# Maxima from 64 stacked rows in two halves of the array, and parts moved in wide transfers

## The chip, the cores and the metric

The kernel runs on one core of a Trainium2 chip. The metric is the time of one execution on the device, in microseconds (us). Times below are from runs of the kernel before and from one profiled execution of it.

## The reference

The input x has 4 batches of 512 tokens with 256 features of 4 values each. Five layers follow one another; all but the first add to their input h and read it through a layer normalization (mean and variance over the 256 features).

```
h = einsum('bhid,oi,od->bho', x, weighted_sum, weight)      # token mixing
h = h + L0_attn(layernorm(h))      # attention over 1024 given keys and values, 16 heads of 16
h = h + L0_ffn(layernorm(h))       # dense layer 256 -> 1024 -> 256, binarized weights, gelu
h = h + L1_attn(layernorm(h))      # gated delta rule, a recurrence over the tokens
h = h + L1_ffn(layernorm(h))       # 8 experts, the likeliest one per token
```

The change touches the second layer and what feeds it. There q = relu(queries Wq + bq), k and v likewise from the keys and values; per head score = q k / 4, attn = softmax(score) over the 1024 keys, a = attn v. The result is laid out with the head's features outside the tokens before it is added to the queries, so that a row of 512 tokens of one feature spans two feature columns of 256.

## The kernel before, in words

**Front.** x comes transposed in four slices of 512 tokens, 2 MB each (`load_x`, three buffers); 16 tiles of 128 tokens are mixed by 16 products each (`mix`). Keys are projected in four units of 128 rows x 512 columns (`key_unit`), queries in eight, two per batch (`queries`), after normalization and a transpose of the batch's four tiles. Each unit is split into three bf16 parts that sum to the fp32 value: ScalarE writes the first part (`project_out`), GpSimd the rest (`take_first`), ScalarE the second part (`middle_out`), GpSimd the third (`take_second`) and then stores all three to DRAM in one transfer (`qk_parts`, feature rows outside). SyncE loads them back so that one head's 16 features lie on 16 partitions and the parts of all pairings that matter lie below one another: six blocks of 16 rows, parts 0, 1, 0, 1, 2, 0 for the keys (`kstk`) and 0, 0, 1, 1, 0, 2 for the queries (`qstk`, two batches deep, `load_queries`). One bf16 product over these 96 rows gives a score nearly in fp32. Rows 96 and 97 hold -1 for the keys and the maxima of the scores, in two bf16 parts, for the queries, so that the product over 98 rows is the score less its maximum.

**Maxima.** For each batch, head, quarter of the 512 tokens and half of the 1024 keys, `maximum(k)` makes a 128 x 512 block of scores from the 96 rows, 512 blocks in all, and VectorE reduces it to one maximum per token (`reduce_max`, with the constant `LEAD` = 48 of them made in the front, seven after each of the tiles 9 to 15, one between two products of `mix`). Four heads make a group m (16 groups, 32 blocks each); GpSimd splits the group's maxima (`pad_maxima`), TensorE transposes them (`turn_maxima`), ScalarE copies the row out (`maxima_row`) and SyncE takes it through DRAM into rows 96 and 97 of `qstk` (`store_maxima`). In the front the blocks rotate through two PSUM banks, in the loop through a ring of three.

**Attention loop.** 128 steps n: group m = n // 8, and one block of 128 keys for its four heads. A step issues the four maxima of a later group, the scores of four heads (two pairs, `scores(n, g)`), and the products with the values of the step before (`attend`, four 32-column products). ScalarE exponentiates. The order on TensorE is maximum, pair 0, maximum, pair 1, maximum, attend, maximum. At the end of a group SyncE takes the output and the row sums through DRAM (`move_quad`): VectorE inverts the sums at step 3 of the next group (`invert_sums`), and SyncE waits for that, stores them, loads them broadcast, and then comes to `store_maxima` of the next group. GpSimd multiplies and adds pairs of groups into h (`add_pair`), normalizes the tiles for the dense layer (`normal_tile`), and in groups 5 to 9 computes the signs of the dense weights in eight chunks (`binarize`). SyncE loads the query parts of batches 2 and 3 in groups 4 and 8, ahead of `move_quad`.

**Order.** Every engine's order is written out by hand; waits are semaphores. SyncE's transfers are one queue in order of issue; ScalarE issues none in this part, GpSimd only the stores of the parts.

Of the kernel before, what the change touches and what calls it, by code (L numbers as in the profile page):

```python
# [9 lines left out]
BF16 = mybir.dt.bfloat16  # L10
# [6 lines left out]
P = 128  # L17
# [20 lines left out]
LEAD = 48  # L38
# [8 lines left out]
def build(nc, a, out, stop):  # L47
    with ExitStack() as ctx:
# [185 lines left out]
        qk_parts = nc.dram_tensor("qk_parts", [3, D, NK + B * S], BF16, kind="Internal").ap()  # L234
# [207 lines left out]
        def max_of(k):  # L442

            head, qt, half = k // 8, k % 8 // 2, k % 2
            return head // NH, head % NH, qt, half
# [10 lines left out]
        def _(sp):  # L456
# [3 lines left out]
            def load_x(b):  # L460
# [13 lines left out]
            sp.dma_start(kstk[NPART:NROW].rearrange("p h (a n) -> p (h a) n", a=2),  # L474
                         mrow[0:2, 0].unsqueeze(1).broadcast_to([2, 2 * NH, S])).then_inc(d_load["q"], 16)
            load_x(1)
            load_x(2)

            order_k, order_q = (0, 1, 0, 1, 2, 0), (0, 0, 1, 1, 0, 2)
            sp.wait_ge(d_kpart, 64)  # L480
            for r, t in enumerate(order_k):
                sp.dma_start(kstk[r * DH:(r + 1) * DH], qk_parts[t, :, 0:NK].rearrange("(h d) n -> d h n", d=DH)).then_inc(d_kstk, 16)
            sp.wait_ge(mm_tok, 4)
            load_x(3)

            def load_queries(b):
                for r, t in enumerate(order_q):
                    sp.dma_start(qstk[r * DH:(r + 1) * DH, b % 2],
                                 qk_parts[t, :, NK + b * S:NK + (b + 1) * S].rearrange("(h d) n -> d h n", d=DH)
                                 ).then_inc(d_qstk[b], 16)  # L490

            sp.wait_ge(v_mm, KC)
            for b in range(2):
                for m in range(2):
                    sp.wait_ge(d_qpart[m], 16 * (b + 1))
                load_queries(b)

            def store_maxima(m):
# [4 lines left out]
                sp.wait_ge(d_mrow[m % 2], 32 * (m // 2) + 16)  # L503
                sp.dma_start(qstk[NPART:NROW, b % 2, 4 * q:4 * q + 4],
                             mx_dram[m % 2].rearrange("(i h) n -> i h n", i=2)).then_inc(d_mrow[m % 2], 16)

            store_maxima(0)
            sp.wait_ge(mm_tok, NT)
# [6 lines left out]
            def move_quad(m):  # L515

                sp.wait_ge(av_out, m + 1)
                sp.wait_ge(d_attc, 16 * m)
# [4 lines left out]
                i, half = divmod(m, 2)  # L523
                if i >= 2:
                    sp.wait_ge(at_add, i - 1)
                sp.dma_start(attc[64 * half:64 * half + 64, i % 2], heads[:, 0:DH].rearrange("c r n -> c r n")).then_inc(d_attc, 16)
                sp.wait_ge(rs_inv, m + 1)
                sp.wait_ge(d_rden, 16 * m)
                sp.dma_start(rr_dram[m % 2].rearrange("c (j k) -> (c j) k", k=16), rs[:, m % 2]).then_inc(d_av, 16)
                sp.wait_ge(d_av, 32 * m + 32)  # L530
                sp.dma_start(rden[64 * half:64 * half + 64, i % 2], rr_dram[m % 2].unsqueeze(1).broadcast_to([4, DH, S])).then_inc(d_rden, 16)

            for j in range(NQ + 1):
                if j in (4, 8):
                    b = j // 4 + 1
                    sp.wait_ge(st_mm, 16 * j)
                    for m in range(2):
                        sp.wait_ge(d_qpart[m], 16 * (b + 1))
# [52 lines left out]
        def _(pool):  # L591
# [21 lines left out]
            def normal_tile(stage, j, done):  # L613

                rstd_of(stage, j)
                pool.wait_ge(ln_rstd, stage * NT + j + 1)
                pool.tensor_scalar(xn[:, j, :], h_res[:, j, :], mv[:, j, 0:1], rstd[:, j:j + 1], ALU.subtract, ALU.mult).then_inc(done, 1)
# [10 lines left out]
            def take_second(u):  # L628
# [3 lines left out]
                pool.wait_ge(pj_split, u + 1)  # L632
                m = u % 2
                cols = (u // 2) * S
                pool.dma_start(qk_parts[:, m * P:(m + 1) * P, cols:cols + S].rearrange("t p n -> p t n"),
                               split_of(u)).then_inc(d_kpart if u < 4 else d_qpart[m], 16)

            def split_queries(b):
                take_first(4 + 2 * b)
                take_first(5 + 2 * b)  # L640
                take_second(4 + 2 * b)
                take_second(5 + 2 * b)
# [10 lines left out]
            def add_pair(i):  # L653

                pool.wait_ge(d_attc, 32 * (i + 1))
                pool.wait_ge(d_rden, 32 * (i + 1))
                pstep(pool.tensor_tensor(attc[:, i % 2], attc[:, i % 2], rden[:, i % 2], ALU.mult))
                row = h_res[:, 2 * i:2 * i + 2, :].rearrange("p f (s u) -> p f u s", u=2)
                pool.tensor_tensor(row, attc[:, i % 2].rearrange("p (f u s) -> p f u s", f=2, u=2), row, ALU.add).then_inc(at_add, 1)
# [26 lines left out]
            take_first(0)  # L686
            take_first(1)
            for u in range(4):
                take_second(u)
                if u < 2:  # L690
                    take_first(u + 2)
            for j in range(4):
                normal_tile(0, j, ln_out)
            split_queries(0)
            for j in range(4, 9):
                normal_tile(0, j, ln_out)
            split_queries(1)
            for j in range(9, 13):
                normal_tile(0, j, ln_out)
            split_queries(2)  # L700
            normal_tile(0, 13, ln_out)
            pad_maxima(0)
            for j in range(14, NT):
                normal_tile(0, j, ln_out)
            split_queries(3)
# [9 lines left out]
            for j in range(1, NQ + 2):  # L715
                if j >= 3 and j % 2:
                    i = (j - 3) // 2
                    for t in range(2 * i, 2 * i + 2):
                        normal_tile(1, t, ln1_out)
                if j + 1 < NQ:  # L720
                    pad_maxima(j + 1)
                if j >= 2 and j % 2 == 0 and j // 2 <= 2 * B:
                    add_pair(j // 2 - 1)
# [62 lines left out]
        def _(act):  # L786
# [3 lines left out]
            def project_out(u):  # L790
# [4 lines left out]
                if u >= 6:  # L795
                    act.wait_ge(d_qpart[u % 2], 16 * (u // 2 - 2))
# [5 lines left out]
            def middle_out(u):  # L802

                act.wait_ge(pj_rest, u + 1)
                act.copy(split_of(u)[:, 1], proj[:, u % 2]).then_inc(pj_mid, 1)

# [12 lines left out]
            def queries_out(b):  # L819
# [3 lines left out]
                project_out(4 + 2 * b)  # L823
                project_out(5 + 2 * b)
                middle_out(4 + 2 * b)
                middle_out(5 + 2 * b)

            def maxima_row(m):

                act.wait_ge(mx_mm, m + 1)  # L830
                if m >= 2:
                    act.wait_ge(d_mrow[m % 2], 32 * (m // 2))
# [4 lines left out]
            project_out(0)  # L837
            project_out(1)
            for u in range(4):
                middle_out(u)  # L840
                if u < 2:
                    project_out(u + 2)
# [11 lines left out]
            act.wait_ge(d_load["q"], 32)  # L854
# [1070 lines left out]
```

## Time and profile before

| | |
|---|---|
| median of 3 runs | 1514.72 us (1511.83 to 1520.32) |
| the profiled execution | 1520.0 us, its span 1518.2 us |
| TensorE busy (PE) | 1190.1 us, 78% of the span |
| VectorE busy (DVE) | 789.8 us, 52% |
| ScalarE busy (ACT) | 502.1 us, 33% |
| GpSimd busy (POOL) | 316.2 us, 21% |
| transfers | 129.23 MB, mean 85 GB/s |
| 512 reductions of the maxima (line 1524) | 322.8 us, 683 ns each |
| 512 products for the maxima (line 1076) | 184.3 us |
| 512 products for the scores (line 1135) | 153.8 us |

Busy times are sums over the whole span and cover stages with different limits. A duration of one instruction holds its pipeline's length too, so instructions that follow each other closely have starts nearer together than their durations say. PE is the matrix product, PEld the load of its weights, SPq SyncE's queue, whose rows are the issue of transfers and not the transfers.

### The profile page before, as it was taken

How to read it: one execution, taken by the hardware profiler on the slowest of the kernel's cores; microseconds unless marked ns; L12 is line 12 of the kernel's file. 1: busy time of each engine (PE TensorE's matmuls, PEld its weight loads, DVE VectorE, ACT ScalarE, POOL GpSimd, SP SyncE). 2: the span in 40 equal slices, each digit the busy share in tenths (PEclk: the TensorE clock that was granted, in tenths of full speed). 3: DMA queues.
4: the chain of work that ended last, by engine and by line, in shares of the span. 5: the costliest groups of instructions: out<-in, count | busy, mean ns of one | idle time of the engine just before them, and what ended most of it. 6: DMA issues, size and time to landing. Idle time of an engine off the chain costs nothing.

```text
span 1518.2 us, 33893 instructions
## 1 busy us (share of the span) xinstructions
PE 1190.1 (78%) x14742; PEld 745.9 (49%) x14742; DVE 789.8 (52%) x1653; ACT 502.1 (33%) x829; POOL 316.2 (21%) x403
## 2 busy tenths in 40 slices
PE   7778998999999999979456154755577559999991
PEld 5544322332323246645234143644455449999991
DVE  2155886797999203313887987366545601121212
ACT  2213776676777831123343011211111211111110
POOL 3535110465511121100211002022200220000004
PEclk9888999999999999979755555555556769999996
DMA  9972004004000020010000000000000189888853
GB/s 318 164 92 101 16 26 61 23 23 63 25 26 20 32 92 1 0 45 1 0 2 2 0 2 2 4 5 5 5 5 5 40 298 370 292 316 291 317 200 114
DMA packets 68709, 129.23 MB, mean 85 GB/s; under 512 B 9234, under 2 KB 47698, under 8 KB 62674
## 3 DMA queue, kind: packets, MB, share of 16 engines
q1 hardware_dynamic: 64930, 115.14, 26.0%
q0 software_dynamic: 3632, 11.93, 2.3%
q8 instruction: 116, 1.90, 0.5%
q14 instruction: 31, 0.25, 0.1%
HBM read 107.60 MB, written 19.40 MB: 84 GB/s over the span
## 4 chain that ended last, share of the span: by engine, by line
PE 64%; DVE 16%; issue 7%; DMA 5%; ACT 4%; POOL 3%; SPq 0%; POOLq 0%; DVEq 0%; ACTq 0%
PE ps L1463 11%; PE ps L1076 7%; PE ps L1148 7%; PE ps L1135 6%; PE ps L1474 5%; PE ps L1239 4%; PE ps L1202 4%; PE ps L1213 4%; DVE arena L1684 3%; PE ps L1088 2%; PE ps L1362 2%; PE ps L1394 2%; DVE arena L1686 2%; DMA av_dram<-arena 2%; DVE arena L1524 1%
## 5 line engine op out<-in xcount | busy, mean ns | idle before, releaser
L1524 DVE TENSOR_REDUCE arena<-ps 128x1 f32<-128x512 f32 x512 | 322.8, 683 | 81.1 <-PE ps L1076 79.8
L864 ACT ACTIVATE arena<-ps 128x1024 f32<-128x1024 f32 x256 | 248.1, 1021 | 89.8 <-PE ps L1135 89.6
L1076 PE MATMUL ps<-arena 96*128 96x512 bf16 x512 | 184.3, 390 | 19.8 <-DMA arena<-qk_parts 10.0
L1463 PE MATMUL ps<-arena 128*128 128x128 f32 x1472 | 170.7, 277 | 1.9 <-issue 1.4
L1463 PEld LDWEIGHTS ps<-arena 128*128 128x128 f32 x1472 | 170.2, 194 | 3.8 <-issue 1.8
L1135 PE MATMUL ps<-arena 98*128 98x512 bf16 x512 | 153.8, 384 | 1.8 <-ACT arena L864 1.4
L1148 PE MATMUL ps<-arena 128*32 128x512 f32 x1024 | 139.0, 615 | 0.6 <-ACT arena L864 0.6
L1855 DVE TENSOR_TENSOR arena<-ps,arena 128x256 f32<-128x256 f32 x92 | 39.1, 425 | 165.4 <-ACT arena L1006 165.4
L1076 PEld LDWEIGHTS ps<-arena 96*128 96x128 bf16 x512 | 42.8, 97 | 162.6 <-DVE arena L1524 116.7
L1006 ACT ACTIVATE arena<-ps 128x256 f32<-128x256 f32 x92 | 35.3, 384 | 207.9 <-PE ps L1463 207.9
L611 POOL TENSOR_TENSOR rstd<-var_eps,minus_half 128x1 f32<-128x1 f32 x64 | 38.6, 604 | 269.4 <-DVE var_eps L1509 269.1
L1474 PE MATMUL ps<-arena 128*128 128x256 f32 x368 | 83.6, 379 | 0.0
L1135 PEld LDWEIGHTS ps<-arena 98*128 98x128 bf16 x512 | 49.0, 99 | 67.6 <-ACT arena L864 15.2
L1362 PE MATMUL ps<-arena 32*32 32x32 f32 x2048 | 40.0, 241 | 41.8 <-issue 24.9
L1474 PEld LDWEIGHTS ps<-arena 128*128 128x128 f32 x368 | 67.9, 189 | 8.9
L782 POOL DMA_INDIRECT arena<-ys_dram,arena x16 | 15.7, 984 | 265.7 <-DMA ys_dram<-arena 261.1
L1290 PE MATMUL ps<-ident,arena 128*128 128x128 f32 x96 | 21.3, 383 | 61.5 <-DVE arena L1691 56.7
L1088 PE MATMUL ps<-arena 128*128 128x256 f32 x256 | 65.7, 387 | 0.2 <-ACT h_res L810 0.2
L1239 PE MATMUL ps<-arena 128*128 128x512 f32 (+1 forms) x192 | 64.5, 500 | 0.5 <-ACT arena L909 0.5
L1202 PE MATMUL ps<-arena 128*128 128x512 f32 x128 | 57.7, 610 | 1.9 <-ACT arena L816 1.9
L769 POOL TENSOR_TENSOR arena<-arena 128x64 f32<-128x64 f32 x124 | 34.5, 300 | 110.5 <-DVE arena L1762 106.2
L1213 PE MATMUL ps<-arena 128*128 128x256 f32 x256 | 55.7, 379 | 0.0
(230 smaller groups left out, 1649.2 us busy)
## 6 DMA issues: line engine op xcount, KB each, us to landing
arena<-in_ew SPq DMA_DIRECT2D x23, 2048.0 KB, 8.2
arena<-in_ew SPq DMA_DIRECT2D x23, 1024.0 KB, 10.7
arena<-in_x_t SPq DMA_DIRECT2D x4, 2048.0 KB, 21.8
arena<-qk_parts SPq DMA_DIRECT2D x24, 256.0 KB, 10.0
qk_parts<-arena POOLq DMA_DIRECT2D x12, 384.0 KB, 6.6
av_dram<-arena SPq DMA_DIRECT2D x16, 256.0 KB, 2.0
arena<-qk_parts SPq DMA_DIRECT2D x6, 512.0 KB, 18.1
xs_dram<-arena POOLq DMA_DIRECT2D x1, 2944.0 KB, 11.8
```

Source lines behind the costliest of these rows:

```text
L864: act.activation(prob[:, n % 2, 2 * g:2 * g + 2, :], ps[:, 2 * g:2 * g + 2, :], ACT.Exp, scale=DH ** -0.5).then_inc(exp_out, 1)
L1076: pe.matmul(ps[:, bank, :], qstk[0:NPART, b % 2, h, qt * P:(qt + 1) * P], kstk[0:NPART, h, half * S:(half + 1) * S], start=True, stop=True ...
L1088: mm = pe.matmul(ps[:, j % 2, 0:D], x_t[j // 4 % X_SLOTS][:, c, (j % 4) * P:(j % 4 + 1) * P], w_tok[:, c, :], start=(c == 0), stop=(c == 7))
L1135: mm = pe.matmul(ps[:, 2 * g + i, :], kstk[0:NROW, h, kc * P:(kc + 1) * P], qstk[0:NROW, m // 4 % 2, h, :], start=True, stop=True)
L1148: mm = pe.matmul(ps[32 * c:32 * c + 32, 6, :], vaug[:, kc, 4 * (m % 4) + c, :], prob[:, n % 2, c, :], start=(kc == 0), stop=(kc == KC - 1) ...
L1202: mm = pe.matmul(ps[:, 4 + m % 2, :], w1[:, c, m * P:(m + 1) * P], xnt[:, c, b * S:(b + 1) * S], start=(c == 0), stop=(c == FC - 1))
L1213: mm = pe.matmul(ps[:, 6 + j % 2, 0:D], hid[:, b % 2, m, i * P:(i + 1) * P], w2[:, m, :], start=(m == 0), stop=(m == HC - 1))
L1239: mm = pe.matmul(ps[:, s0 + i, 0:n], xnt4[:, c, t * P:(t + 1) * P], w_cat[:, c, lo:lo + n], start=(c == 0), stop=(c == FC - 1))
L1362: mm = pe.matmul(ps[32 * b:32 * b + 32, r, 32 * hh:32 * hh + 32], wq_t5[32 * r:32 * r + 32, t, hh, par, b, :], state[32 * r:32 * r + 32, b ...
L1463: mm = pe.matmul(ps[:, m, (2 * half + i) * ET:(2 * half + i + 1) * ET], ew1[:, slot, c, col:col + P], xst[:, t % 2, c, :], start=(c == 0), ...
L1474: mm = pe.matmul(ps[:, 4 + t % 2, 0:D], eu[:, t % 2, m, :], ew2[:, slot, m, :], start=(m == 0), stop=(m == HC - 1))
L1524: dve.tensor_reduce(mxq[:, m % 2, half, qt, h % 4:h % 4 + 1], ps[:, bank, :], AX.X, ALU.max).then_inc(max_out, 1)
```

## The change

Maxima are made from the first 64 of the 96 stacked rows. Heads 8 to 15 are stacked from partition 64 on: their first 64 rows lie on partitions 64 to 127, the last 32 on 0 to 31, the -1 rows and maxima on 32 and 33, and partitions 34 to 63 are zero (two new fills on VectorE). A group holds heads 2q, 2q+1, 8+2q and 9+2q, and successive blocks alternate between the lower and the upper half of the rows. TensorE's order in a step becomes two maxima, both pairs of scores, two maxima, attend. Scores of the upper heads are products over 128 rows.

In DRAM the parts are laid out by part, feature, head and column. Each unit's parts are stored by three transfers, two issued by ScalarE and one by SyncE, instead of one by GpSimd. SyncE loads `kstk` in six transfers (64, 16 and 16 rows by 8 heads, twice), and a batch of `qstk` in six of 32 rows by 8 heads. The third slice of x is issued behind the key loads, the fourth behind the first query loads. In the loop, query loads come behind `move_quad`; sums are inverted at step 5; the output is added by batches of four groups in two halves; sums and outputs are loaded in two transfers each, as is the row of maxima. In the front VectorE normalizes the tiles instead of GpSimd, whose part is the reciprocal root.

```diff
+            m, c, qt, half = k // 32, 2 * (k % 2) + k % 32 // 16, k % 16 // 4, k % 4 // 2
+        def head_of(m, c):
+            return 2 * (m % 4) + c % 2 + 8 * (c // 2)
+        def part_rows(u, t):
+            i, m = divmod(u, 2)
+            rows = k_parts[t, :, 8 * m:8 * m + 8, S * i:S * i + S] if u < 4 else q_parts[i - 2, t, :, 8 * m:8 * m + 8]
+            return rows.rearrange("d h n -> h d n")
...
-            for r, t in enumerate(order_k):
-                sp.dma_start(kstk[r * DH:(r + 1) * DH], qk_parts[t, :, 0:NK].rearrange("(h d) n -> d h n", d=DH)).then_inc(d_kstk, 16)
+            sp.wait_ge(d_kpart, 192)
+            rows_k = k_parts.rearrange("t d h n -> (t d) h n")
+            for r, h in ((0, 0), (64, 8)):
+                heads = rows_k[:, h:h + 8].rearrange("r h n -> r (h n)")
+                rest = (r + 64) % P
+                sp.dma_start(kstk[r:r + 64, h:h + 8].rearrange("p h n -> p (h n)"),
+                             heads[0:2 * DH].unsqueeze(0).broadcast_to([2, 2 * DH, 8 * NK])).then_inc(d_kstk, 16)
+                sp.dma_start(kstk[rest:rest + 16, h:h + 8].rearrange("p h n -> p (h n)"), heads[2 * DH:3 * DH]).then_inc(d_kstk, 16)
+                sp.dma_start(kstk[rest + 16:rest + 32, h:h + 8].rearrange("p h n -> p (h n)"), heads[0:DH]).then_inc(d_kstk, 16)
             load_x(2)
...
+                for base, h in ((0, 0), (64, 8)):
+                    parts = q_parts[b, :, :, h:h + 8].rearrange("t d h n -> t d (h n)")
+                    for r, rows in ((base, parts[0].unsqueeze(0).broadcast_to([2, DH, 8 * S])),
+                                    (base + 32, parts[1].unsqueeze(0).broadcast_to([2, DH, 8 * S])),
+                                    ((base + 64) % P, parts[0:3:2])):
+                        sp.dma_start(qstk[r:r + 32, b % 2, h:h + 8].rearrange("p h n -> p (h n)"), rows).then_inc(d_qstk[b], 16)
...
+                rows = mx_dram[m % 2].rearrange("(i c) n -> i c n", i=2)
+                for r, h in ((NPART, 0), (32, 2)):
+                    sp.dma_start(qstk[r:r + 2, b % 2, 4 * h + 2 * q:4 * h + 2 * q + 2], rows[:, h:h + 2]).then_inc(d_mrow[m % 2], 16)
...
-                sp.dma_start(rden[64 * half:64 * half + 64, i % 2], rr_dram[m % 2].unsqueeze(1).broadcast_to([4, DH, S])).then_inc(d_rden, 16)
+                for f in range(2):
+                    sp.dma_start(rden[rows, f], rr_dram[m % 2, 2 * f:2 * f + 2].unsqueeze(1).broadcast_to([2, DH, S])).then_inc(d_rden, 16)
 
             for j in range(NQ + 1):
-                if j in (4, 8):
-                    b = j // 4 + 1
-                    sp.wait_ge(st_mm, 16 * j)
-                    load_queries(b)
                 if j:
                     move_quad(j - 1)
+                if j in (4, 8):
+                    sp.wait_ge(st_mm, 16 * j)
+                    load_queries(j // 4 + 1)
                 if j + 1 < NQ:
                     store_maxima(j + 1)
...
-                pe.matmul(ps[:, bank, :], qstk[0:NPART, b % 2, h, qt * P:(qt + 1) * P], kstk[0:NPART, h, half * S:(half + 1) * S],
+                pe.matmul(ps[:, bank, :], qstk[rows, b % 2, h, qt * P:(qt + 1) * P], kstk[rows, h, half * S:(half + 1) * S],
...
-                if n % KC == 3 and n >= KC:
+                if n % KC == 5 and n >= KC:
                     invert_sums(n // KC - 1)
```

## Rows read from the trace of the kernel before

**Rows 1.** window table, loop: us, busy by engine, clock, DMA share, GB/s
```profile
301.90:325.00 23.10, 23.10 (x134) 7.02 (x133) 20.29 (x35) 16.61 (x19) 12.37 (x12) 1.00 0.08 25
```

**Rows 2.** chain of waits, one loop step: start us, us, what
```profile
339.32 0.54 PE ps L1076 x2
...
340.29 0.22 PE ps L1076
...
342.15 0.32 PE ps L1076
```

**Rows 3.** timeline of VectorE, front: start, us, engine, line, operation
```profile
95.58 4.46 DVE L1524 TENSOR_REDUCE arena<-ps 128x1 f32<-128x512 f32 x7
...
100.69 0.68 DVE L1524 TENSOR_REDUCE arena<-ps 128x1 f32<-128x512 f32 x1
```

**Rows 4.** timeline of SyncE's queue, one undisturbed group of heads
```profile
301.93 0.35 SPq L519 DMA_DIRECT2D av_dram<-arena  x1
...
311.22 0.34 SPq L529 DMA_DIRECT2D rr_dram<-arena  x1
312.65 0.53 SPq L531 DMA_DIRECT2D arena<-rr_dram  x1
313.87 0.29 SPq L502 DMA_DIRECT2D mx_dram<-arena  x1
316.20 0.24 SPq L504 DMA_DIRECT2D arena<-mx_dram  x1
325.04 0.34 SPq L519 DMA_DIRECT2D av_dram<-arena  x1
```

**Rows 5.** timeline of SyncE, the two groups with query loads
```profile
235.74 3.02 SPq L488 DMA_DIRECT2D arena<-qk_parts  x6
240.44 0.34 SPq L519 DMA_DIRECT2D av_dram<-arena  x1
...
271.91 0.35 SPq L519 DMA_DIRECT2D av_dram<-arena  x1
...
348.51 0.34 SPq L519 DMA_DIRECT2D av_dram<-arena  x1
...
378.12 0.34 SPq L519 DMA_DIRECT2D av_dram<-arena  x1
```

**Rows 6.** timeline of TensorE, front
```profile
31.29 7.09 PE L1028 MATMUL ps<-arena 128*128 128x256 f32 x32
...
53.59 17.43 PE L1088 MATMUL ps<-arena 128*128 128x256 f32 x80
...
87.52 0.61 PE L1076 MATMUL ps<-arena 96*128 96x512 bf16 x1 [9.95 <-DMA arena<-qk_parts]
```

**Rows 7.** timeline of SyncE's queue, front: the key loads
```profile
34.86 2.87 SPq L482 DMA_DIRECT2D arena<-qk_parts  x6
```

**Rows 8.** window table: x slices, keys, a group output, its broadcast sums
```profile
26.00:32.00 6.00, 6.00 (x30) 5.28 (x29) 0.00 (x0) 0.74 (x2) 1.44 (x2) 1.00 1.04 406
44.00:60.00 16.00, 13.20 (x44) 8.50 (x45) 0.76 (x3) 5.14 (x10) 8.78 (x9) 0.77 1.07 110
...
453.00:454.25 1.25, 1.25 (x10) 0.56 (x7) 0.90 (x3) 0.35 (x2) 0.00 (x0) 1.00 0.23 88
460.80:461.60 0.80, 0.80 (x10) 0.16 (x8) 0.80 (x2) 0.80 (x2) 0.00 (x0) 1.00 0.26 95
```

**Rows 9.** timeline of GpSimd, front: its last key store
```profile
26.97 0.77 POOL L635 DMA_DIRECT2D qk_parts<-arena  x1 [0.30 <-POOL arena L631]
```

**Rows 10.** groups of instructions, normalization: busy, mean ns, idle before
```profile
L617 POOL TENSOR_SCALAR xn<-h_res,mv,rstd 128x256 f32<-128x256 f32 x32 | 39.3, 1227 | 3.4
...
L1515 DVE TENSOR_SCALAR xn<-h_res,mv,rstd 128x256 f32<-128x256 f32 x16 | 6.5, 405 | 0.4 <-POOL rstd L611 0.4
```

**Rows 11.** timeline of GpSimd, loop: first operations of two chunks
```profile
335.04 1.50 POOL L674 TENSOR_SCALAR arena<-arena 128x512 f32<-128x512 f32 x1
...
343.63 1.50 POOL L674 TENSOR_SCALAR arena<-arena 128x512 f32<-128x512 f32 x1
```

More of the change, by code:

```diff
@@ new lines, in _ @@
+            for u in range(4):
+                store_second(u)
+            sp.wait_ge(d_kpart, 192)
[7 more added lines that the diff above has]
+                sp.dma_start(kstk[rest + 16:rest + 32, h:h + 8].rearrange("p h n -> p (h n)"), heads[0:DH]).then_inc(d_kstk, 16)
@@ L492, in _ @@
             sp.wait_ge(v_mm, KC)
             for b in range(2):
-                for m in range(2):
-                    sp.wait_ge(d_qpart[m], 16 * (b + 1))
+                store_second(4 + 2 * b)
+                store_second(5 + 2 * b)
                 load_queries(b)
+                if b == 0:
+                    sp.wait_ge(mm_tok, 4)
+                    load_x(3)
+            store_second(8)
+            store_second(9)
             def store_maxima(m):
@@ L651, in pad_maxima, with add_batch @@
                 pool.tensor_tensor(mpad[:, s, :, 4:8], mxm, mpad[:, s, :, 0:4], ALU.subtract).then_inc(mx_pad, 1)
[L653 to L659, printed above, removed]
+            def add_batch(b):
+                pool.wait_ge(d_attc, 128 * (b + 1))
+                pool.wait_ge(d_rden, 128 * (b + 1))
+                for f in range(2):
+                    pstep(pool.tensor_tensor(attc[:, f], attc[:, f], rden[:, f], ALU.mult))
+                    row = h_res[:, 4 * b + 2 * f:4 * b + 2 * f + 2, :].rearrange("p f (s u) -> p f u s", u=2)
+                    pool.tensor_tensor(row, attc[:, f].rearrange("p (f u s) -> p f u s", f=2, u=2), row, ALU.add).then_inc(at_add, 1)
             def binarize(c):
@@ L715, in _ @@
             for j in range(1, NQ + 2):
[L716 to L719, printed above, removed]
                 if j + 1 < NQ:
                     pad_maxima(j + 1)
-                if j >= 2 and j % 2 == 0 and j // 2 <= 2 * B:
-                    add_pair(j // 2 - 1)
+                if j >= 4 and j % 4 == 0:
+                    add_batch(j // 4 - 1)
+                if j >= 5 and j % 4 == 1:
+                    for t in range(j - 5, j - 1):
+                        normal_tile(t)
                 for _ in range(1 + j % 2 if 5 <= j < 10 else 0):
@@ L836, in _ @@
             act.wait_ge(d_load["bias"], 16)
[L837 to L842, printed above, removed]
+            split_pair(0)
+            split_pair(2)
             for j in range(4):
@@ L853, in _ @@
             tok_copy(14)
-            act.wait_ge(d_load["q"], 32)
+            act.wait_ge(d_load["q"], 48)
             maxima_row(0)
@@ L1062, in maximum @@
             def maximum(k):
-                b, h, qt, half = max_of(k)
+                m, c, qt, half = max_of(k)
+                h, b, rows = head_of(m, c), m // 4, slice(64 * (c // 2), 64 * (c // 2) + 64)
                 if k % 128 == 0:
@@ L1168, in _ @@
                 ks = [k for k in range(LEAD + 4 * n, LEAD + 4 * n + 4) if k < NM]
-                for i, k in enumerate(ks[:2]):
+                for k in ks[:2]:
                     maximum(k)
-                    scores(n, i)
-                if not ks:
-                    scores(n, 0)
-                    scores(n, 1)
-                for k in ks[2:3]:
+                scores(n, 0)
+                scores(n, 1)
+                for k in ks[2:]:
                     maximum(k)
@@ L1178, in _ @@
                     attend(n - 1)
-                for k in ks[3:]:
-                    maximum(k)
                 if n % KC == 4 and n // KC + 1 < NQ:
```

186 lines of the change are left out of this document (101 added, 85 removed).

## The prediction

> **What bounds the kernel now.** I read the busy table and the 40 slices first, then the window table by stage, the chain of waits through the attention loop, SyncE's own queue, and last the window table cut to single transfers. The change touches only the front and the attention loop of 128 steps, the first 14 of the 40 slices. What follows keeps its code.
>
> In an undisturbed stretch of the loop TensorE is busy 23.10 of 23.10 us and VectorE 20.29 [rows 1]: TensorE sets the pace, at 2.83 us a step (339.32 to 342.15), of which one of the four maxima takes 0.22 [rows 2]. VectorE is close behind: seven reductions take 4.46 us, so 0.63 each and 2.53 for the four of a step [rows 3]. Eight steps are one group of four heads, 23.1 us from one store of the attention output to the next; within it SyncE stores the inverted sums 9.3 us after that store, broadcasts them back, and only then writes the row of maxima (313.87) and reads it back (316.20), 8.8 us before the next group's store [rows 4].
>
> Two groups are slower, 31.5 us (240.44 to 271.91) and 29.6 (348.51 to 378.12), because the six loads of the next batch's query parts, 3.02 us of issue, stand ahead of the store [rows 5]. The front waits for data: TensorE stands 9.95 us until 87.52 for the first query parts [rows 6], after the key loads went out at 34.86 [rows 7].
>
> How a transfer uses the DMA engines decides this case [rows 6 to 8], and the reader is to see two columns there. Loads to 128 partitions keep all 16 engines busy and move 406 GB/s. The part loads, 16 partitions each, also keep all 16 busy, and move 110. The load of 64 partitions whose source counts heads outermost (4 heads, 16 rows each) has a share of 0.23, which is 4 engines of 16, and 88 GB/s; the broadcast of the sums, also 4 outermost, 0.26 and 95 GB/s [rows 8]. Each busy engine thus moves 23 to 24.5 GB/s in all but the 16-partition loads; I take 24.
>
> **Part 1, the wide transfers.** The two 1 MB key loads of 64 rows, and all six query loads of a batch, now have a source whose outermost count is 2 (two broadcast copies, or parts 0 and 2 of three). As 4 outermost ran on 4 engines, I take 2 engines, 48 GB/s, less than half of the 110 that they replace. Bounds for one engine, from the same rows: 22.8 to 25.6 GB/s.
>
> *By the Trainium skill, "DMA: Bandwidth & Descriptors", section "Why a DMA increments its semaphore by 16 and not by 1", the number of engines is the largest up to 16 that divides both sides' slowest counts, and on SyncE's and ScalarE's queues it is the lowest-numbered ones. By that rule the trace agrees on 4 (shares 0.23 and 0.26); that it would be the same two engines each time no row shows.*
>
> The front, as times on those two engines. The last key part is stored at about 27 us (GpSimd's issue at 26.97 [rows 9]; the new order of the splits ends there too, since it is the same chain of three operations a unit), landed at 29 (an output store lands in 2.03 us, 301.93 to 303.96 [rows 4]). Then: two key loads, 524 kB an engine at 24 GB/s, 43.7 us; four 16-row loads, 16 kB an engine each, 2.7; the third x slice, now queued behind them, 131 kB an engine, 5.5. That is 81 us. The query parts' third store goes through the same engines, 3 us with its landing: 84. Six query loads, 786 kB an engine, 32.8 us, and 1.4 to the first byte: 118, against 87.5. TensorE has its other work up to there done (without waits its 80 products of tiles 4 to 8 take 17.4 us [rows 6]), so the first maximum is 30.5 us late. In the seven tiles that follow, VectorE also takes over the normalization, 0.41 us each (as it does in a later stage now [rows 10]); it has 5.11 us from tile to tile (95.58 to 100.69 [rows 3]), no slack, so +0.4 a tile, less 0.8 at the last, where GpSimd took 1.23: +2. ScalarE's 24 stores cost it issue time, hidden under those waits; unhidden some 0.5 us each (SyncE's issues [rows 4]), 12 at most. The zero fills on VectorE (8192 elements each; even at a reduction's 0.63 us per 512 that is 10 us) lie in its waits for data. **Front: +33** (24 to 45).
>
> **Part 2, groups with query loads (two).** The loads now come after the sums, but the row of maxima of the next group is written behind them on the same engines. From the start of a group's scores: VectorE ends step 5 at 15.6 us (0.9 for the scores, 22 reductions of 0.63, inversion and slack 0.8); the sums go out and land 1.43 later (311.22 to 312.65), two broadcasts are issued (2 x 0.53) [rows 4], then the six loads (3.0): 21. The loads hold the engines from 22 to 55; the row lands, is read back in two loads (0.5) and lands again, 3.7 together (2.33 from write to read and about 2 to land, less the overlap with the loads): 58.5. The scores of the next group wait for it. 58 against 31.5 and 29.6: **+55** (45 to 65).
>
> **Part 3, maxima side by side and the later inversion (12 other groups).** Two maxima of a pair in the two halves save up to 2 x 0.22 a step: TensorE 2.39, so VectorE sets the pace, 32 x 0.63, 0.7 for a tile's statistics and 0.5 for the small reductions, 21.4 us a group: −1.7. But the inversion moves from step 3 to step 5, and the row's write stands behind it on SyncE: 15.6 + 0.1 + 1.43 + 1.06 to the write; 2.33 to the read, plus 1.3 because two broadcasts of 65 kB an engine on two engines take 2.7 us instead of 1.4; 0.5 and 2.0 for the reads: 24.3, a period of 24.0 against 23.1. The group then lasts as long as the row's path, not as TensorE's work: +0.9 x 12 = **+11** (−20 if the row is in time, +24 if reads and broadcasts each take a microsecond more).
>
> **Part 4, GpSimd.** Four tiles' normalization now come together before two chunks of weight sign, 8.6 us each (335.04 to 343.63 [rows 11]). In groups 5 and 9 the next maxima's padding comes some 2 us after TensorE wants it: **+4** (0 to 8). Single batches instead of pairs for the output add come 10 us later at the end, under the dense layer's first products: 0.
>
> Sum: 33 + 55 + 11 + 4 = +103 on the profiled execution's 1520.0. The median before is 1514.7, so I forecast 1615 (ends: 49 to 142, 1564 to 1657).
>
> **Rivals.** *1, the loads are as wide as their rows* (faster). If all engines take part and 32 rows at once run twice as fast as 16, 220 GB/s, the keys take 9.5 + 9.5 us, the x slice is in at 53, the queries at 62; TensorE, which could begin the projection when the values end at 38.4 [rows 6], is at the first maximum at 38.4 + 7 + 17.4 + 5 = 68, 19.5 us earlier; front −17. Query groups +2, the other groups −5 (row at 23.0, period 22.7), GpSimd +4: −16, 1499 (1480 to 1518). It decides from about 100 GB/s a load upwards. For it: share 1.07 at 110 GB/s says that not engines but the 16 rows limit today's loads. Against it: the 64-row load's 88 GB/s at share 0.23. *The Trainium skill, "SBUF — State Buffer", section "Door 1: The DMA port swizzle", says that 16 partitions reach 4 of 16 ports and 32 or 64 reach 8, which would give this rival's doubling; by that rule the trace agrees at 16 rows (110 GB/s) and has no load of 32.* Chance 0.10.
>
> *2, two engines, but other ones each time.* Then six query loads run on twelve engines: keys in at 53, x at 58, queries at 70, front −15; query groups +3, others +5, GpSimd +4: 1512 (1500 to 1525). No row speaks for it, none against. Chance 0.06.
>
> *3, the maxima don't run side by side.* Then TensorE keeps 2.83 a step, step 5 ends 2 us later in each group, and with it the row: +2 x 14 on the forecast, 1643. For it: no 64-row product in the trace. Against: the four 32-column products of the attention step, which do overlap. Chance 0.14; this is in the forecast's range.
>
> **How the numbers follow.** Forecast 0.70, its own range 1564 to 1657; rivals 0.10, 0.06, 0.14. The range 1550 to 1655 leaves out rivals 1 and 2 and a few hundredths of tail. A difference of 0.5%, 7.6 us, is what can be told from none. Faster (below 1507): most of rival 1 and a third of rival 2, 0.10; same 0.04; slower 0.86.
>
> **What would show it.** First maximum near 118 us (rival 1: 68); a DMA share near 0.13 and 48 GB/s while query parts load; TensorE standing about 30 us before the scores of groups 5 and 9, released by the read of the row; VectorE, not TensorE, without gaps between steps; in ordinary groups a wait of 2 to 3 us at the first scores. The forecast falls if the share in the query loads is near 1, or if the first scores never wait for the row.

## The result and the profile after

The changed kernel takes 1702.63 us (median of 4 runs, 1691.55 to 1708.62) beside 1517.52 for the kernel before on the same chip: ratio 1.121 (95% interval 1.113 to 1.129). It is slower, as forecast, but by 185 us and not by 103, and lies above the forecast's range. The profiled execution took 1708.62 us, its span 1706.8: 188.6 over the span before.

Where the time went can be read from three moments of each trace: the first product for the maxima, the first of the 16 stores of the attention output, and the last of these. Before: 87.5, 170.7, 530.3. After: 154.3, 267.8, 724.6. The front is 97.1 us longer, the loop 97.2, all the rest 5.7 shorter.

From the page of the changed kernel, TensorE's busy share and its granted clock in 40 slices of 42.7 us, and the group of the products for the scores; the last line is the same group in the kernel before:

```profile
PE   7323989856881989899897461556556746999992
...
PEclk9755599977996989999999555555555577999996
...
L1167 PE MATMUL ps<-arena 98*128 98x512 bf16 (+1 forms) x478 | 140.5, 402 | 108.3 <-DMA arena<-mx_dram 104.2
...
L1135 PE MATMUL ps<-arena 98*128 98x512 bf16 x512 | 153.8, 384 | 1.8 <-ACT arena L864 1.4
```

TensorE has three holes: slices 2 to 4 in the front, of which 3 and 4 and the busy slice 5 are at the clock's lower level (0.5, 1.2 GHz), and in the loop slices 9 and 10 and slice 13, the two groups with query loads. TensorE stands 108.3 us before products for the scores, 104.2 of them for the row of maxima; before it stood 1.8, none of it for the row.

**The front.** SyncE's queue (start, issue time, line), then the window table (busy time of PE, PEld, DVE, ACT, POOL; granted clock, DMA share, GB/s):

```profile
33.46 0.57 SPq L503 DMA_DIRECT2D arena<-k_parts  x1
...
37.98 1.99 SPq L471 DMA_DIRECT2D arena<-in_x_t  x1
47.65 58.87 SPq L494 DMA_DIRECT2D q_parts<-arena  x2
115.36 4.77 SPq L517 DMA_DIRECT2D arena<-q_parts  x6
```

```profile
60.00:65.00 5.00, 0.00 (x0) 0.00 (x0) 0.00 (x0) 0.00 (x0) 0.00 (x0) 0.65 0.12 28
75.00:80.00 5.00, 0.00 (x0) 0.00 (x0) 0.00 (x0) 0.00 (x0) 0.00 (x0) 0.50 0.11 36
95.00:100.00 5.00, 0.00 (x0) 0.00 (x0) 0.00 (x0) 0.00 (x0) 0.00 (x0) 0.50 0.12 42
155.00:205.00 50.00, 49.87 (x95) 19.34 (x95) 22.97 (x43) 2.33 (x7) 2.07 (x4) 0.50 0.09 37
...
215.00:220.00 5.00, 4.87 (x17) 2.03 (x15) 4.76 (x10) 0.37 (x1) 1.31 (x3) 1.00 0.30 99
```

The key loads run at a share of 0.12, which is 2 engines of 16, but at 28 to 42 GB/s and not at 48. No engine computes meanwhile, and SyncE stands 58.87 us with its next two stores. TensorE's timeline (in brackets: idle before, and what ended it), then the kernel before:

```profile
114.06 6.42 PE L1120 MATMUL ps<-arena 128*128 128x256 f32 x16 [56.49 <-DMA arena<-in_x_t]
...
154.33 0.61 PE L1108 MATMUL ps<-arena 64*128 64x512 bf16 x1 [27.31 <-DMA arena<-q_parts]
154.86 1.22 PE L1120 MATMUL ps<-arena 128*128 128x256 f32 x2
156.02 0.60 PE L1108 MATMUL ps<-arena 64*128 64x512 bf16 x1
```

```profile
90.05 0.63 PE L1076 MATMUL ps<-arena 96*128 96x512 bf16 x1
...
91.33 0.63 PE L1076 MATMUL ps<-arena 96*128 96x512 bf16 x1
```

The third x slice is in at 114, the query loads take another 39 us from issue to the first maximum (before: [rows 6]). From then on one 64-row product and two 128-row products take 1.69 us (154.33 to 156.02); the kernel before needed 1.28 for the same at the same clock (90.05 to 91.33). The window of 50 us says that TensorE was busy 49.87 of them and yet kept the lower clock throughout. Later (last row) the same alternation runs at the upper clock; there the unit takes 0.95 us against 0.65.

**The loop.** SyncE in a group with query loads, then in another group from the store of the sums to the read of the row of maxima (L534 is the store of the row, L538 its read, L554 the output store), then TensorE:

```profile
347.23 0.35 SPq L554 DMA_DIRECT2D av_dram<-arena  x1
...
364.13 6.10 SPq L517 DMA_DIRECT2D arena<-q_parts  x6
370.28 4.55 SPq L534 DMA_DIRECT2D mx_dram<-arena  x1
398.33 0.54 SPq L538 DMA_DIRECT2D arena<-mx_dram  x2
405.15 0.35 SPq L554 DMA_DIRECT2D av_dram<-arena  x1
```

```profile
594.66 0.34 SPq L565 DMA_DIRECT2D rr_dram<-arena  x1
596.10 1.22 SPq L568 DMA_DIRECT2D arena<-rr_dram  x2
597.36 0.44 SPq L534 DMA_DIRECT2D mx_dram<-arena  x1
600.99 0.54 SPq L538 DMA_DIRECT2D arena<-mx_dram  x2
```

```profile
400.20 1.87 PE L1167 MATMUL ps<-arena 98*128 98x512 bf16 x4 [33.77 <-DMA arena<-mx_dram]
...
576.27 1.24 PE L1167 MATMUL ps<-arena 98*128 98x512 bf16 x4 [2.42 <-DMA arena<-mx_dram]
...
579.84 0.61 PE L1108 MATMUL ps<-arena 64*128 64x512 bf16 x2
580.38 1.04 PE L1167 MATMUL ps<-arena 98*128 98x512 bf16 x3
581.36 0.39 PE L1108 MATMUL ps<-arena 64*128 64x512 bf16 x2
581.67 1.06 PE L1180 MATMUL ps<-arena 128*32 128x512 f32 x8
...
583.00 1.04 PE L1167 MATMUL ps<-arena 98*128 98x512 bf16 x4
...
602.74 1.02 PE L1167 MATMUL ps<-arena 98*128 98x512 bf16 x4 [3.04 <-DMA arena<-mx_dram]
```

The two groups with query loads last 57.92 and 57.91 us, of which TensorE stands some 34 (400.20). The maxima of a pair do run side by side: the two take 0.31 us to the next start (581.36 to 581.67), where one alone took 0.22 before, and a step takes 2.62 (580.38 to 583.00) against 2.83 [rows 2]. But most other groups last 25.7 to 28.3 us, because the first scores stand 2.4 to 4.4 us for the row. (The group behind the first query loads lasts 35.6, and 30.0 before: both times it holds extra products for the dense layer's weights.) And after that wait the first step takes 4.11 us (576.27 to 580.38).

### The profile page after: what moved, and what is told of

The parts are those of the page before. It is cut to its first block, busy times and chain, and to the rows that moved or that the text cites. A ratio compares the mean times of both kernels' runs of the same rounds, so it can differ in the third digit from the quotient of the medians.

```text
span 1706.8 us, 33931 instructions
## 1 busy us (share of the span) xinstructions
PE 1214.3 (71%) x14708; PEld 729.6 (43%) x14742; DVE 808.9 (47%) x1671; ACT 502.4 (29%) x829; POOL 285.9 (17%) x375
## 4 chain that ended last, share of the span: by engine, by line
PE 54%; DVE 16%; DMA 12%; issue 7%; SPq 5%; POOL 4%; ACT 3%; ACTq 0%; POOLq 0%; DVEq 0%
PE ps L1491 10%; DMA mx_dram<-arena 6%; PE ps L1167 5%; PE ps L1502 5%; PE ps L1180 4%; PE ps L1108 4%; PE ps L1267 4%; PE ps L1120 4%; PE ps L1230 3%; SPq L494 3%; PE ps L1241 3%; DVE arena L1731 2%; DMA arena<-q_parts 2%; DVE arena L1544 2%; PE ps L1390 2%
## 5 line engine op out<-in xcount | busy, mean ns | idle before, releaser
L1544 DVE TENSOR_REDUCE arena<-ps 128x1 f32<-128x512 f32 x512 | 329.2, 684 | 224.4 <-PE ps L1108 222.6
L1167 PE MATMUL ps<-arena 98*128 98x512 bf16 (+1 forms) x478 | 140.5, 402 | 108.3 <-DMA arena<-mx_dram 104.2
L1491 PEld LDWEIGHTS ps<-arena 128*128 128x128 f32 x1472 | 169.4, 193 | 4.4 <-issue 2.4
L1108 PE MATMUL ps<-arena 64*128 64x512 bf16 x512 | 126.7, 416 | 31.2 <-DMA arena<-q_parts 27.3
L1180 PE MATMUL ps<-arena 128*32 128x512 f32 x1024 | 147.4, 650 | 0.6 <-ACT arena L895 0.6
L1120 PE MATMUL ps<-arena 128*128 128x256 f32 x256 | 86.8, 477 | 56.5 <-DMA arena<-in_x_t 56.5
L1108 PEld LDWEIGHTS ps<-arena 64*128 64x128 bf16 x512 | 29.2, 93 | 209.6 <-DVE arena L1544 144.9
L1167 PEld LDWEIGHTS ps<-arena 98*128 98x128 bf16 (+1 forms) x512 | 40.5, 100 | 180.4 <-issue 124.5
L1120 PEld LDWEIGHTS ps<-arena 128*128 128x128 f32 x256 | 52.9, 226 | 80.1 <-DMA arena<-in_x_t 56.9
L1502 PE MATMUL ps<-arena 128*128 128x256 f32 x368 | 83.6, 379 | 0.0
L1528 DVE BATCH_NORM_STATS2 bn<-h_res 128x6 f32<-128x256 f32 x64 | 27.0, 422 | 98.6 <-ACT h_res L848 83.2
L1502 PEld LDWEIGHTS ps<-arena 128*128 128x128 f32 x368 | 67.9, 189 | 8.9
L1390 PE MATMUL ps<-arena 32*32 32x32 f32 x2048 | 40.0, 241 | 40.3 <-issue 23.5
L1230 PE MATMUL ps<-arena 128*128 128x512 f32 x128 | 57.7, 610 | 1.9 <-ACT arena L854 1.9
```

The costliest lines, as they stand in the source:

```text
L1108: pe.matmul(ps[:, bank, :], qstk[rows, b % 2, h, qt * P:(qt + 1) * P], kstk[rows, h, half * S:(half + 1) * S], start=True, stop=True).then ...
L1120: mm = pe.matmul(ps[:, j % 2, 0:D], x_t[j // 4 % X_SLOTS][:, c, (j % 4) * P:(j % 4 + 1) * P], w_tok[:, c, :], start=(c == 0), stop=(c == 7))
L1167: mm = pe.matmul(ps[:, 2 * g + i, :], kstk[rows, h, kc * P:(kc + 1) * P], qstk[rows, m // 4 % 2, h, :], start=True, stop=True)
L1180: mm = pe.matmul(ps[32 * c:32 * c + 32, 6, :], vaug[:, kc, head_of(m, c), :], prob[:, n % 2, c, :], start=(kc == 0), stop=(kc == KC - 1), ...
L1230: mm = pe.matmul(ps[:, 4 + m % 2, :], w1[:, c, m * P:(m + 1) * P], xnt[:, c, b * S:(b + 1) * S], start=(c == 0), stop=(c == FC - 1))
L1390: mm = pe.matmul(ps[32 * b:32 * b + 32, r, 32 * hh:32 * hh + 32], wq_t5[32 * r:32 * r + 32, t, hh, par, b, :], state[32 * r:32 * r + 32, b ...
```

## The experiments

Ratios are to the kernel before on the same chip, with 95% intervals; the changed kernel's is 1.121. Stage times are from each profile, which tells them better than the totals: the front of the kernel before came out 5 us apart in two executions of the same front code (170.7, 165.6). e1 to e8 have two runs each, e9 to e11 four to ten; the medians of the kernel before, on the chips of e1 to e4, e5 to e8 and e9 to e11, are 1505.06, 1513.44 and 1511.02 us. "Loop" is from the first to the last output store, "groups 4 and 8" are the two with query loads.

| kernel | ratio | first maximum | first output store | loop | groups 4 and 8 |
|---|---|---|---|---|---|
| before | 1 | 87.5 | 170.7 | 359.6 | 31.5, 29.6 |
| changed | 1.121 | 154.3 | 267.8 | 456.8 | 57.9, 57.9 |
| e1_keys32 | 1.095 (1.087 to 1.103) | 102.8 | 208.8 | 456.7 | 57.7, 58.1 |
| e2_q16 | 1.083 (1.066 to 1.100) | 128.1 | 240.3 | 419.5 | 38.3, 40.3 |
| e3_both | 1.049 (1.040 to 1.057) | 78.0 | 184.0 | 413.7 | 37.3, 38.9 |
| e4_inv3 | 1.097 (1.089 to 1.106) | 153.3 | 266.8 | 400.3 | 51.6, 51.2 |
| e5_lead96 | 1.109 (1.105 to 1.114) | 154.9 | 234.8 | 457.3 | 57.6, 58.2 |
| e6_swap | 1.089 (1.085 to 1.094) | 121.4 | 236.7 | 425.2 | 41.7, 43.7 |
| e7_before64 | 1.053 (1.047 to 1.059) | 87.1 | 194.3 | 412.2 | 34.3, 38.0 |
| e8_before_inv5 | 1.025 (1.021 to 1.029) | 86.9 | 165.6 | 398.5 | 27.3, 27.3 |
| e9_all | 0.982 (0.979 to 0.985) | 77.9 | 157.5 | 344.9 | 21.5, 21.4 |
| e10_earlyq | 0.997 (0.995 to 0.999) | 78.0 | 157.4 | 366.6 | 34.2, 32.6 |
| e11_front64 | 1.000 (0.995 to 1.005) | 78.3 | 193.6 | 346.1 | 21.5, 21.4 |

**The loads, one kind at a time.**

```diff
-sp.dma_start(kstk[r:r + 64, h:h + 8]..., heads[0:2 * DH].unsqueeze(0).broadcast_to([2, 2 * DH, 8 * NK]))
+for copy in range(2):
+    sp.dma_start(kstk[r + 32 * copy:r + 32 * copy + 32, h:h + 8]..., heads[0:2 * DH])
```

> Each 64-row load of the stacked keys becomes two 32-row loads without a doubled leading dimension; everything else is the changed kernel. If the late front (first maximum at 154 us) comes from the key loads being carried by 2 of the 16 DMA engines (share of busy time 0.12), the loads now spread over all engines, the third x slice lands at 55 to 60 us instead of 114, and only the query loads (35 us) are left on two engines: first maximum at 90 to 100 us, total about 1645 us (-60). Rival, the loads are late because SyncE's queue is full and not because of the engines: the third x slice stays after 100 us and the time within 10 us of the changed kernel's 1703.

First maximum 51.5 us earlier, at 102.8, and the third x slice in at 62.5: the engines, not the queue. SyncE's long stop, now 2.29 us, was a result of the slow loads. The median, 1650.15 us, is near the forecast's 1645, and the front is 59.0 us shorter; by the ratio, on another chip, the gain is 39 us, give or take 17 (an estimate from the two intervals).

```diff
-for r, rows in ((base, parts[0]...broadcast_to([2, DH, 8 * S])), (base + 32, parts[1]...), ((base + 64) % P, parts[0:3:2])):
-    sp.dma_start(qstk[r:r + 32, b % 2, h:h + 8]..., rows)
+for i, t in enumerate((0, 0, 1, 1, 0, 2)):
+    r = (base + DH * i) % P
+    sp.dma_start(qstk[r:r + DH, b % 2, h:h + 8]..., parts[t])
```

> The query loads of a batch go as twelve 16-row loads in place of six wide ones with a doubled leading dimension; the key loads stay wide. If two engines carry the wide loads, the share in the query loads' windows rises from 0.12 to near 1 and the rate from 52 to about 110 GB/s: front 20 us earlier, groups 4 and 8 of the loop 58 us down to about 40 (two times 18), total about 1647 us (-56). Rival, the 58 us are set by what the queue issues around the loads (store of the maxima, landing): twelve issues take longer than six, groups 4 and 8 stay at 55 us or more and the time within 15 us of 1703.

Window tables of the query loads in a loop group, first this kernel and then the changed one:

```profile
336.00:346.00 10.00, 2.23 (x15) 0.44 (x13) 3.52 (x6) 1.94 (x2) 3.47 (x3) 0.72 0.99 145
```

```profile
380.00:385.00 5.00, 0.00 (x0) 0.00 (x0) 0.00 (x0) 0.00 (x0) 0.00 (x0) 0.50 0.13 52
```

Share 0.99 against 0.13, 145 GB/s against 52: with the same bytes, groups 4 and 8 are 18 to 20 us shorter. Front −27.5; 1632.3 us against 1647 forecast.

> Narrow loads for keys and queries together. First maximum at about 70 us (before: 87.5; changed: 154). Theory on the clock, that TensorE comes to the seven front tiles at its lower level because of the 90 us in which it waited, and stays there while 64-row and 128-row products alternate: without the long wait the granted clock is up, a tile takes 7.1 us and not 12.7, the loop starts at about 135 us instead of 244 (-108), and groups 4 and 8 give another 36: about 1558 us. Rival, the alternation itself can't hold the clock whatever came before: the first tiles take 12.7 us again, +22, about 1580 us.

The first maximum comes at 78.0 us, earlier than before the change; yet the first output store is 13 us later than before. The window table, two stretches of the seven tiles:

```profile
100.00:105.00 5.00, 5.00 (x10) 2.00 (x10) 2.47 (x6) 0.37 (x1) 0.55 (x1) 0.50 0.01 0
...
120.00:125.00 5.00, 4.21 (x18) 2.01 (x19) 3.42 (x8) 1.67 (x5) 0.55 (x1) 1.00 0.00 0
```

TensorE had stood only 3.4 us before the first maximum. The clock fell in that wait and was at 0.50 from 78 to 117 all the same. My theory, that it was the 90 us of waiting, is wrong; the rival, 1580 us, is what was measured. But the alternation did not bring down a clock that was up: here from 118 on, as in the changed kernel from 211 to 232, the same units ran at 1.00.

**What alternates in the front.**

```diff
+if k < LEAD:
+    rows = slice(0, P if c // 2 else NPART)
```

> The changed kernel, but the maxima of the front (first batch, first tile of work) read all their stacked rows (0 to 97, heads 8 to 15 all 128), so no product of 64 rows stands between the 128-row products of the seven tiles there; loads and loop are the changed kernel's. Theory: the alternation of 64-row and 128-row products holds TensorE's granted clock at 0.50 for some 50 us and costs .30 us a change besides; with full rows the clock comes up within 10 us, a tile takes 5 to 6 us, the seven tiles 45 to 55 us instead of 90: total 1660 to 1670 us (-33 to -43). Rival, the clock is down because TensorE waited 90 us before, whatever comes after: the tiles still take over 11 us at first and the gain is under 12 us.

```profile
150.00:160.00 10.00, 4.84 (x15) 3.51 (x17) 3.07 (x5) 0.00 (x0) 0.00 (x0) 0.58 0.19 69
160.00:170.00 10.00, 9.95 (x45) 6.87 (x45) 9.86 (x22) 0.74 (x2) 1.10 (x2) 1.00 0.10 35
```

After the same long wait the clock is up within 10 us, and VectorE is at its limit (9.86 of 10). From first maximum to first output store it takes 79.9 us, against 113.5 in the changed kernel and 83.2 before: the alternation costs 33.6 us, all that the tiles had lost. The total, 1677.67 us, is 8 above the forecast; the span is 29.6 below the changed kernel's, and by the ratios the gain is 17, give or take 14.

The same on the kernel before, whose maxima read rows 0 to 95, with single 64-row products and nothing side by side:

```diff
-pe.matmul(ps[:, bank, :], qstk[0:NPART, ...], kstk[0:NPART, ...])
+pe.matmul(ps[:, bank, :], qstk[0:64, ...], kstk[0:64, ...])
```

> The kernel before with one edit: its maxima read rows 0 to 63 in place of 0 to 97, one head at a time, nothing side by side; loads, order and inversion are the kernel before's. Theory, a change between a 64-row and a 128-row product costs time of its own (.30 us an alternation in the changed kernel's front): front +10 to +15 us and half clock for longer there, loop 3 to 4 us a group slower: 1555 to 1590 us. Rival, a product of fewer rows costs the same as before wherever it stands, and the .30 us come from the pairs in two halves of the array: within 10 us of the kernel before.

One step of its loop:

```profile
373.92 0.60 PE L1076 MATMUL ps<-arena 64*128 64x512 bf16 x2
374.45 0.61 PE L1135 MATMUL ps<-arena 98*128 98x512 bf16 x2
374.99 0.39 PE L1076 MATMUL ps<-arena 64*128 64x512 bf16 x1
375.31 0.61 PE L1135 MATMUL ps<-arena 98*128 98x512 bf16 x2
375.85 0.39 PE L1076 MATMUL ps<-arena 64*128 64x512 bf16 x1
376.16 1.06 PE L1148 MATMUL ps<-arena 128*32 128x512 f32 x8
377.16 0.60 PE L1076 MATMUL ps<-arena 64*128 64x512 bf16 x2
```

A step takes 3.24 us against 2.83 [rows 2], at the upper clock: a lone maximum costs 0.32 and not 0.22, a pair of scores before a maximum 0.54 and not 0.44. Four changes between 64-row and 98-row products a step, 0.10 each; a group 26.4 instead of 23.1. In the front the clock stood at 0.50 until 112 and the first output store came 23.5 us late, more than the 10 to 15 forecast; the total, 1592.3 us, is just over the theory's 1590. So a lone 64-row product among longer ones is dearer by itself, and only the pairs side by side pay for it. Whether the changes or the smaller number of rows at work keep the clock down was not separated.

**The port.**

```diff
-kstk[r:r + 64, ...] <- heads[0:2 * DH] broadcast_to([2, 2 * DH, 8 * NK])
+for t in range(2):
+    kstk[r + 32 * t:r + 32 * t + 32, ...] <- heads[DH * t:DH * t + DH] broadcast_to([2, DH, 8 * NK])
...
+pair = the 32 rows of parts 0 and 1, loaded twice without a doubled dimension
```

> The two stacking orders are exchanged: keys lie as part 0 twice, part 1 twice (16-row copies side by side, by loads with a doubled leading dimension), queries as parts 0, 1, 0, 1 by 32-row loads without it. The products are the same. The key loads still go on two DMA engines, but these write rows 16 apart in place of 32 apart. Theory, that two engines writing rows p and p+32 at once share a port and so reach 28 to 43 GB/s together: now about 52 GB/s, as the query loads show, third x slice in at 83 to 90 us instead of 114, and the query loads over all engines: total about 1610 to 1625 us. Rival, the low rate is that of any two-engine load of keys (long rows, written while the x slices and stores are under way): x slice at 114 again, and only the query loads' gain, about 1640 us or more.

```profile
75.00:80.00 5.00, 0.00 (x0) 0.00 (x0) 0.00 (x0) 0.00 (x0) 0.00 (x0) 0.50 0.13 56
```

Two engines again (0.13), now 50 to 56 GB/s from 60 to 85 us against 28 to 36 in the changed kernel: the rate was forecast right. The slice came in at 96.6, later than I said, and the time, 1647.3 us, is in the rival's range: two of the six query loads still have an outermost count of 2, and groups 4 and 8 last 41.7 and 43.7 us. That an engine here writes 16 rows and there 32 goes along with the distance of the copies, and was not separated from it. Nor does the distance explain the rate alone: the load of a group's output in the kernel before, 4 heads of 16 rows each, also has engines that write rows 32 apart at the same time, and moved 88 GB/s at a share of 0.23, about 24 an engine [rows 8]. And in the changed kernel the rate rose from 28 to 42 in the course of the same two loads.

**The inversion.**

```diff
-if n % KC == 5 and n >= KC:
+if n % KC == 3 and n >= KC:
```

> The changed kernel with the inversion of the row sums issued after the third step of a group in place of the fifth, as in the kernel before. In 12 groups the first scores wait about 3 us for the maxima's read and then run for a while at the lower clock (row of scores 26 to 28 us). If the late inversion makes that wait, it goes, and with it the clock stays up: 21.6 us a group, -60, about 1645 us; if only the wait goes and the clock stays, -36, about 1667 us. Rival, the wait is set by the pairs of maxima themselves and not by the inversion: within 8 us of 1703.

```profile
288.25 0.35 SPq L554 DMA_DIRECT2D av_dram<-arena  x1
...
296.08 0.35 SPq L565 DMA_DIRECT2D rr_dram<-arena  x1
...
302.31 0.54 SPq L538 DMA_DIRECT2D arena<-mx_dram  x2
309.68 0.35 SPq L554 DMA_DIRECT2D av_dram<-arena  x1
```

The row is read 7.4 us before the next output store, and the group lasts 21.43 us. Six groups do so; five others, behind the query loads or where GpSimd normalizes tiles or has its chunks, take 23 to 31. The scores now stand 57.6 us for the row, in 3 places, against 104.2 in 14. The loop is 56.5 us shorter, near the theory's 60, front unchanged. The same edit the other way on the kernel before:

> The kernel before with one edit: the inversion of the row sums after the fifth step of a group in place of the third. Theory, in the kernel before the maxima are stored at a time that the inversion's end sets only in part, and there is about 2 to 4 us of room: +1 to +3 us a group, 10 to 40 us in all, 1515 to 1545 us. Rival, the room in the kernel before covers it: no change (within 6 us), and the wait in the changed kernel is the later inversion together with the shorter step.

```profile
L1135 PE MATMUL ps<-arena 98*128 98x512 bf16 x512 | 158.4, 393 | 33.6 <-DMA arena<-mx_dram 31.8
```

The loop is 38.9 us longer, at the upper end of what the first theory said: groups of 25.8 to 29.7 us (34.2 behind the first query loads), and the scores, which never waited for the row before, stand 31.8 us for it. The inversion comes two steps, 5.7 us, later and most groups are 2.6 to 4.2 us longer; so the room that the theory named was there, by this estimate some 2 us, and didn't suffice.

**All that the runs point to.** e9 joins the loads of e1 and e2, full rows in the front, the inversion at step 3, and issues the query loads behind the store of the maxima:

```diff
+if j + 1 < NQ:
+    store_maxima(j + 1)
 if j in (4, 8):
     sp.wait_ge(st_mm, 16 * j)
     load_queries(j // 4 + 1)
-if j + 1 < NQ:
-    store_maxima(j + 1)
```

> The changed kernel with what the single runs point to, all together: keys and queries by 32-row and 16-row loads, full rows for the maxima of the front, the inversion after the third step, and the query loads of groups 4 and 8 issued behind the store of the maxima in place of ahead of it. What is left of the change in the loop is the pairs of 64-row maxima. Theory: front as in the kernel before (first maximum 78 us against 87.5, clock up within 10 us, loop start within 10 us of before), 12 groups at 21.4 us against 23.1 (-20), groups 4 and 8 near 24 against 30 (-12), no half-clock stretch after the first scores: 1455 to 1490 us, faster than both. Rival, the groups are then bound by something else near 23 us and the pairs give nothing: 1495 us or more, no faster than the kernel before.

```profile
237.12 0.54 SPq L537 DMA_DIRECT2D arena<-mx_dram  x2
237.78 5.39 SPq L516 DMA_DIRECT2D arena<-q_parts  x12
243.36 0.34 SPq L553 DMA_DIRECT2D av_dram<-arena  x1
```

1482.44 us (5 runs), 0.982 of the kernel before: faster than both, by 1.8% (1.5 to 2.1) than the kernel before. Front −13.2, loop −14.7. The loads now go out when the row has been read, and cost their group nothing (21.5). The group behind the first loads, 30.8, holds 24 more products for the dense layer's weights, as before the change (30.0). In two others, 27.7 and 28.0, TensorE waits 4.5 us for the padding of the maxima, which stands behind GpSimd's chunks, and part of the gain stays there.

> The same, but with the query loads ahead of the store of the maxima, as in the changed kernel. Tells what the place of the loads is worth when they go over all engines. Theory: the narrow loads in groups 4 and 8 delay the maxima's read by 10 to 15 us each, groups of 32 to 38 us: 20 to 30 us more than the version with the loads behind. Rival, once the loads are spread they are covered by the work in hand: under 8 us between the two.

The loop is 21.7 us longer, all of it in groups 4 and 8 (34.2 and 32.6 for 21.5 and 21.4, 23.8 together), less 2.1 that the groups behind them give back. Spread over 16 engines the loads still stand in the row's way.

> The version with all edits, but the maxima of the front from 64 rows one at a time, as in the changed kernel. Theory: clock at 0.50 for about 40 us from the first maximum on, as with the narrow loads alone, then 7.1 us a tile: 25 to 35 us more than with full rows. Rival, under 10 us.

First output store 36 us later, with the clock at 0.50 from 80 to 130. That alone uses up what the rest of e9 gains.

## Why the prediction was wrong

Right were the sign, the two engines (share 0.12, 52 GB/s in the query loads; one load after the other, 34 us for six, so rival 2's changing engines are out) and the step on **the groups with query loads**: +55 forecast, 57.9 each measured against 58, +54.7 together. Rival 1 fell with the share, and rival 3 with the pairs in 0.31 us. (The forecast 1615 is 3 us under its own sum, 1514.7 + 103.)

**The step that failed is the front, +33 forecast and +97 measured**; two of its terms were mis-sized.
- *The key loads, "524 kB an engine at 24 GB/s, 43.7 us".* The engines gave 14 to 21 GB/s each. The third x slice came in at 114 and not 81, the first maximum at 154.3 and not 118: +36 us on top. I took the rate from short loads whose engines write 16 rows each [rows 8]; here two engines write 32 rows each, in copies 32 rows apart. With 16 rows each, 16 apart (e6), the two reach 50 to 56 GB/s together. The Trainium skill, "SBUF — State Buffer", section "Door 1: The DMA port swizzle", says that partitions p and p + 32 lie on the same port and p + 16 on another. The direction of e6 agrees with that rule, but the 24 GB/s an engine of [rows 8], with rows 32 apart too, don't show such a cost. Why the engines were slow stays open; that the two-engine loads made the front late is shown by e1.
- *The seven tiles, "+0.4 a tile ... +2".* I looked for VectorE's time and asked nothing of TensorE, since its products there have fewer rows. Measured +30.3: full rows (e5) take it all away. Each change of rows costs time, and once the clock is down, it stays down for 25 us (e7) to 49 (the changed kernel) of alternating products. Before, with 96 and 128 rows, it was at 0.50 for some 5 us after a wait of 9.95 us [rows 6]. The Trainium skill, "TensorEngine Tiling (Array Packing)", section "Key Properties", says that a change of the tiling mode drains the array. The runs agree in that each change costs: 0.10 us in the loop (e7), 0.30 there and back in the front. The forecast lacked this price.

**The other groups were mis-sized too: +11 forecast, with GpSimd's +4, and +42.5 measured.** The mechanism was as described: the row's path sets the group, and its pieces were right (sums' store to broadcast 1.44, row's store to read 3.63 against 1.43 and 3.63). But the row's path took 26.5 us (576.27 to 602.74) and not 24.3, since the inverted sums go out 18.4 us after the first scores (576.27 to 594.66) and not 15.7. Of that, 1.5 us is the first step at the lower clock after the wait for the row, 4.11 against 2.62. So the wait feeds itself: it slows the next group's start and with that delays the next row. The rest is the transpose of the maxima, which waits 0.58 for GpSimd's padding, and steps a little longer. Step 3 in place of 5 takes 56.5 us off the loop, groups with loads included, and six groups then last 21.4 us; so there the side-by-side maxima were worth 1.7 us a group, as forecast, and the later inversion lost it.

The sum of the measured terms is 97.1 + 54.7 + 42.5 − 5.7 = 188.6. My bounds for the two failed terms came from rows without long loads on two engines and without 64-row products; the range should have gone further up there.

## What to carry to other kernels

Before a transfer is made wider, look at the outermost count of its source and destination: it set how many engines worked here (share 0.12 for a count of 2), and 12 narrow loads beat six wide ones by 18 us. Here a 64-row product that stood alone among longer ones was dearer than one of 96 rows (0.32 us against 0.22); put such products together, side by side, and keep them out of stretches where each is followed by a full one. When a step moves later, go along its path to the next instruction that the bounding engine waits for, with the engine's speed after a wait and not only before it.

## What the runs showed of the hardware

- TensorE can be busy 49.87 of 50 us with a granted clock of 0.50 all along, when 64-row and 128-row products alternate. It rose in the changed kernel in a stretch of eight 128-row products (205.75 to 210.70, full from 209 on). In e1, e3 and e7 it rose while they still alternated, 39, 39 and 25 us after the first maximum, and it then stayed up for the rest of them. What decides this was not tried.
- Two engines writing 32 rows each, in copies 32 rows apart, moved 28 to 42 GB/s together; with 16 rows each, 16 apart, 50 to 56. Which of the two differences counts is open.
- With those loads under way SyncE stood 58.87 us with the issue of its next two stores; with the loads of e6, 41.27, and with those of e1, over all engines, 2.29.
